# Moving waits and casts in the steps of a mixture-of-experts stage (graph layer, attention and feed-forward on one core)

**Trace summary.** How to read it: one execution, slowest core, us unless ns; L and a number is a source line. 1 busy time by engine, 2 the same in 40 slices (tenths; PEclk the granted TensorE clock), 3 DMA queues, 4 the chain that set the end, 5 groups by cost and what they waited for, 6 DMA issues and landing times.

```text
span 2999.7 us, 42070 instructions
## 1 busy us (share of the span) xinstructions
PE 2816.5 (94%) x14756; PEld 2313.1 (77%) x14756; DVE 2372.0 (79%) x2957; ACT 1799.7 (60%) x2509; POOL 67.8 (2%) x74
## 2 busy tenths in 40 slices
PE   9999999999899989999999989998999899989998
PEld 8878988777777767777777777777777777767777
DVE  8766369888788878887888878887888788888888
ACT  7632225666666666665666656666666566666664
POOL 0100000000000000000000000000000000000001
PEclk9999999999999999999999999999999999999999
DMA  3111124766666656666666566666666666656676
GB/s 108 36 56 57 57 71 140 235 201 201 208 210 206 207 189 202 199 209 211 200 199 207 186 194 210 203 207 201 207 206 211 209 203 211 204 185 201 205 241 230
DMA packets 270286, 549.14 MB, mean 183 GB/s; under 512 B 16673, under 2 KB 82465, under 8 KB 269927
## 3 DMA queue, kind: packets, MB, share of 16 engines
q1 hardware_dynamic: 265954, 532.11, 53.9%
q0 software_dynamic: 3936, 14.06, 1.5%
q10 hardware_dynamic: 162, 0.08, 0.0%
HBM read 537.49 MB, written 8.70 MB: 182 GB/s over the span
## 4 chain that ended last, share of the span: by engine, by line
PE 73%; DVE 20%; issue 5%; ACT 2%; DMA 0%; ACTq 0%; DVEq 0%; SPq 0%
PE ps L2163 19%; PE ps L2167 19%; PE ps L2166 19%; DVE c_lo L1631 12%; DVE resid L1731 4%; PE ps L1927 3%; PE ps L1964 2%; PE ps L1966 2%; PE ps L1965 2%; ACT c_hi L871 1%; DVE r_h L1660 1%; PE ps L2055 1%; PE ps L2053 1%; PE ps L2054 1%; PE ps L2214 1%
## 5 line engine op out<-in xcount | busy, mean ns | idle before, releaser
L1631 DVE TENSOR_TENSOR c_lo<-raw,c_hi 128x1024 fp32r<-128x1024 f32 x892 | 1057.6, 1217 | 331.9 <-ACT c_hi L871 331.7
L871 ACT CAST c_hi<-raw 128x1024 fp32r<-128x1024 f32 x892 | 912.9, 1048 | 259.3 <-PE ps L2167 80.8
L2163 PE MATMUL ps<-tok_hi,c_hi 128*128 128x314 f32 x1792 | 559.9, 312 | 20.6 <-ACT eout L960 20.6
L2166 PE MATMUL ps<-tok_lo,c_hi 128*128 128x314 f32 x1792 | 557.3, 311 | 0.0
L2167 PE MATMUL ps<-tok_hi,c_lo 128*128 128x314 f32 x1792 | 557.2, 311 | 0.0
L2163 PE MATMUL ps<-c_hi,xgT_hi 128*97 128x512 f32 x1024 | 406.6, 397 | 22.1 <-issue 22.1
L2167 PE MATMUL ps<-c_hi,xgT_lo 128*97 128x512 f32 x1024 | 403.3, 394 | 0.0
L2166 PE MATMUL ps<-c_lo,xgT_hi 128*97 128x512 f32 x1024 | 403.1, 394 | 0.0
L2163 PEld LDWEIGHTS ps<-tok_hi,c_hi 128*128 128x128 f32 x1792 | 344.9, 192 | 24.3 <-ACT eout L960 22.7
L2166 PEld LDWEIGHTS ps<-tok_lo,c_hi 128*128 128x128 f32 x1792 | 345.1, 193 | 1.1
L2167 PEld LDWEIGHTS ps<-tok_hi,c_lo 128*128 128x128 f32 x1792 | 343.4, 192 | 0.0
(11 more groups left out here) (286 smaller groups left out, 4152.7 us busy)
## 6 DMA issues: line engine op xcount, KB each, us to landing
raw<-in_L_ffn_rg SPq DMA_DIRECT2D x256, 512.0 KB, 6.4
raw<-in_L_ffn_ru SPq DMA_DIRECT2D x256, 512.0 KB, 4.0
raw<-in_L_ffn_rd SPq DMA_DIRECT2D x256, 512.0 KB, 4.5
raw<-in_L_ffn_sg SPq DMA_DIRECT2D x64, 512.0 KB, 6.5
raw<-in_L_ffn_su SPq DMA_DIRECT2D x64, 512.0 KB, 6.4
raw<-in_L_ffn_sd SPq DMA_DIRECT2D x64, 512.0 KB, 7.3
wl<-in_L_mix_w_qkv SPq DMA_DIRECT2D x6, 2048.0 KB, 8.1
wl<-in_L_gnn_W SPq DMA_DIRECT2D x2, 2048.0 KB, 22.2
```

The costliest lines, as they stand in the source:

```text
L871: nc.scalar.copy(c_hi[u % RING][:], raw_at_(q, r)[:]).then_inc(sem("hi_done"), 1 + (U - order.units) * (u == order.units - 1))
L1631: V.tensor_tensor(c_lo[u % RING][:], raw_at_(q, r)[:], c_hi[u % RING][:].bitcast(F32), ALU.subtract).then_inc(sem("lo_done"), 1 + (U - ord ...
L2163: m = MM(out_, l_hi, r_hi, start=first, stop=False, skip_group_check=skip)
L2166: MM(out_, l_hi, r_lo, start=False, stop=False, skip_group_check=skip)
```

**Old kernel.**

| what | value |
|---|---|
| time, median of 3 runs | 2999.4 us (2997.05 to 3000.64) |
| the profiled execution's own time | 3001.31 us |
| its span in the profile | 2999.7 us |
| TensorE matmul (PE) busy | 2816.5 us, 94% |
| VectorE (DVE) busy | 2372.0 us, 79% |
| ScalarE (ACT) busy | 1799.7 us, 60% |
| DMA, share of 16 engines, hardware queue | 53.9% |
| chain that ended last | PE 73%, DVE 20%, issue 5%, ACT 2% |

**Task.**

```python
xg = xf[dispatch]                                   # 8 experts x 97 tokens x 1024
gate = jax.nn.silu(jnp.einsum('ech,ehi->eci', xg, rg))
up = jnp.einsum('ech,ehi->eci', xg, ru)
eout = jnp.einsum('eci,eih->ech', gate * up, rd)
...
shared = jax.nn.silu(x @ sg) * (x @ su) @ sd
return shared + SCALE * routed.reshape(b, s, h)
```

**Patch.** On TensorE, the first products of the shared down ask for the split of the plain tokens alone; the wait for the split pair sums stands ahead of the first product that uses them. On ScalarE, the casts of units 19 and 20 go ahead of the first two bank copies, that of unit 21 ahead of the last four, and that of unit 29 behind the cast of the turned half 0. On VectorE, the splits of units 20 and 21 go ahead of adds, and the product for the second inner half (`routed_inner(1)`) goes from behind the split of unit 32 to behind that of unit 29, the low part of its turn from behind unit 34 to behind unit 31. In the first step of an expert, the turn of its tokens goes from ahead of the seven products to inside them, half by half, through one PSUM bank for both halves, and its casts and splits move accordingly.

```diff
-        self.x_bank = (X0 + 3, A0 + 1) if sd_units == 4 else (A0, A0 + 1)
+        self.x_bank = (A0 + 1, A0 + 1) if sd_units == 4 else (A0, A0 + 1)
...
ScalarE, step:
             hi(1)
-            if q == 0:
-                tokens_hi(0)
-                tokens_hi(1)
             hi(2)
...
             seed(1, TO_B)
+            if q == 0:
+                tokens_hi(0)
             hi(5)
             hi(6)
             hi(7)
             keep_e7(0)
+            if q == 0:
+                tokens_hi(1)
             keep_e7(1)
...
             hi(18)
+            hi(19)
+            hi(20)
             down_seed(0)
             down_seed(1)
-            hi(19)
             last_out(0)
             last_out(1)
-            down_seed(2)
-            down_seed(3)
-            hi(20)
-            down_seed(4)
-            down_seed(5)
-            for u in range(21, 27):
+            hi(21)
+            for n in range(2, 6):
+                down_seed(n)
+            for u in range(22, 27):
                 hi(u)
...
             silu_routed(1)
-            hi(29)
             turned_hi(0)
-            for u in range(30, 35):
+            for u in range(29, 35):
                 hi(u)
             turned_hi(1)
...
VectorE, factors and step:
                 lo(order.s + F_S3)
-                if tokens:
-                    tokens_lo(0)
-                    tokens_lo(1)
                 sums(F_S2)
...
                 lo(order.s + F_A22)
+                if tokens:
+                    tokens_lo(0)
                 lo(order.s + F_S4)
...
             for u in range(7, 12):
                 lo(u)
+                if q == 0 and u == 7:
+                    tokens_lo(1)
...
             lo(19)
+            lo(20)
             p7_add(0)
             p7_add(1)
-            lo(20)
+            lo(21)
             for p in range(2):
                 down_add(DOWN_B[p], (D_P2A, D_P2B)[p], 2 * p, 0, 1 if p else 3)
-            lo(21)
...
             turned_lo(0)
-            for u in range(29, 33):
+            lo(29)
+            routed_inner(1)
+            lo(30)
+            lo(31)
+            turned_lo(1)
+            for u in range(32, 35):
                 lo(u)
-            routed_inner(1)
-            lo(33)
-            lo(34)
-            turned_lo(1)
...
TensorE, shared_down_products:
-                pe.wait_ge(sem("sh_ready"), count(e, q, 3, 3 + ONE))
+                pe.wait_ge(sem("sh_ready"), count(e, q, 3, 2 + ONE))
                 split(s0)
...
                 split(s2)
+                pe.wait_ge(sem("sh_ready"), count(e, q, 3, 3 + ONE))
                 for p in range(2):
...
TensorE, step:
+            product(0, F_A11)
+            pe.wait_ge(sem("rd_added"), count(e, q, 2, 1))
+            product(1, F_A11)
             if q == 0:
-                turn_expert()
-            for i in order.seq:
-                if i == F_S3 and q == 0:
-                    pe.wait_ge(sem("xgT_ready"), e * 2 + 1)
+                turn_expert((0,))
+                product(0, F_S3)
+                product(0, F_S2)
+                pe.wait_ge(sem("xgT_ready"), e * 2 + 1)
+                turn_expert((1,))
+                product(0, F_A12)
+                pe.wait_ge(sem("xgT_ready"), e * 2 + 2)
+                for i in (F_S3, F_S2, F_A12):
+                    product(1, i)
+            else:
+                for i in (F_S3, F_S2, F_A12):
+                    product(0, i)
+                    product(1, i)
+            for i in (F_S1, F_A22, F_S4):
                 product(0, i)
-                if i == F_A11:
-                    pe.wait_ge(sem("rd_added"), count(e, q, 2, 1))
-                if i == F_S3 and q == 0:
-                    pe.wait_ge(sem("xgT_ready"), e * 2 + 2)
                 product(1, i)
```

More of the change, by code:

```diff
@@ L2216, in turn_inner, with turn_expert @@
                 m.then_inc(sem("t_done"), 1)
-            def turn_expert():
+            def turn_expert(halves=(0, 1)):
                 pe.wait_ge(sem("xg_in"), e * 16 + 16)
                 pe.wait_ge(sem("tlo_done"), count(e, q, 2, ONE))
-                for half in range(2):
+                for half in halves:
                     for k in range(4):
```

**Outcome.** Faster: a run takes 4.0% less time than it did.

The changed kernel takes 2879.96 us (median of 4 runs, 2873.95 to 2885.78) against 3000.02 us for the kernel before on the same chip: a ratio of 0.9596, 95% interval 0.9567 to 0.9624, or 120 us less. Its profiled execution took 2882.55 us.

What follows compares the result with a forecast made beforehand. TensorE was taken to bound the steps, VectorE next; 49 + 15 + 61 + 20 + 16 = 161 us, less some 20 for new waits, gave 141 us off: 2858 us, range 2818 to 2912.

Steps and rivals of the forecast that it cites:

- What bounds the steps: In the steps: TensorE sets the time, standing still 87 us in a 1,200 us stretch, nearly all at waits the change touches.
- The pair sums, 49 us: Shared down: TensorE's wait of 1.62 us a step for the split pair sums goes, 49 us in 30 steps.
- The casts of units 19 to 21, 15 us: Behind the shared down: earlier casts feed VectorE sooner and save two thirds of TensorE's 22 us wait, 15 us.
- The second inner half, 61 us and 20 us for the clock: Second inner half: product 3.5 us earlier ends TensorE's 2.04 us wait, 61 us; faster matmuls behind it, 20 us.
- The slow matmuls: Behind the second inner half's wait: matmuls average 419 ns against 397, 33 us in 30 steps, of which 20 counted.
- The expert's tokens, 16 us: Experts' first steps: waits of 4.7 us each, 33 us in seven; half counted, 16 us, as low parts come late.
- 20 us for new waits: Whole kernel: a shorter step leaves VectorE less room, so some 20 us is taken off for waits that come up anew.
- The prediction's way to the other side: Tail of each step: late token splits and VectorE falling behind bring new 5 us waits, 3010 us; slower given 0.03.

**Why the prediction held as a sum and not in its parts.**

The predicted 2858 us, range 2818 to 2912, holds the 2880 measured. But the sum of 161 us less 20 came out near 120 because two terms of it were far off in opposite directions; that the total lay in the range is luck in that respect. In the order in which they were measured, the casts took 85 us off, the pair sums and the tokens together 93 more, and the second inner half gave 59 back: about 119 us.

- **What bounds the steps.** The prediction said that TensorE's waits in the steps set the time. That holds: idle time of TensorE fell by 103.4 of the 118.8 us that the span lost.
- **The pair sums, 49 us.** The mechanism held and the size nearly so: with this one wait for the split of the pair sums put back, TensorE stood still 49.1 us more at it, and the kernel took 38 us longer.
- **The casts of units 19 to 21, 15 us.** This term was mis-sized, and these casts are the largest single cause of the measured gain. The prediction counted only TensorE's wait behind the shared down. Moved alone in the kernel before, these casts, with their splits on VectorE, took 85 us off (2998.83 to 2913.74 us): the wait behind the shared down went, and the wait at the turn of the second inner half fell from 62.8 to 21.6 us, since VectorE no longer stood for casts that came behind ScalarE's bank copies and needed 2.33 us less up to that half in one step. The slow matmuls behind that wait went with it: 397 ns on average instead of 419, and 23.8 us less busy time. The pair sums and the token turn, added to these casts, bring the kernel to 2821.15 us, 93 us less, where the prediction had 65 for the two: TensorE's idle time fell by 69.1 us (121.4 to 52.3) and its busy time by 25.1 us, the mean granted clock rising from 0.990 to 0.998. The prediction counted slow clock at the second inner half alone.
- **The second inner half, 61 us and 20 us for the clock.** This step failed: "VectorE ran four casts, 4.62 us, in front of the product; now one, so 3.5 us earlier, more than the wait." (The four are splits, which VectorE does.) The step left out when the inputs of the product are ready: its new place comes before TensorE's gate and up products end, and VectorE, in order, then waits, 0.70 us for them and 0.62 us for the cast of the turned half in one step, 40.1 us in 30 steps. All behind it comes later, up to the sum that two casts of ScalarE wait for, and the copy of `eout` stands behind those casts. So TensorE's wait left the turn, where the earlier casts had already brought it down to 21.8 us, and 62.5 us stand at the copy, over 30 steps. With this part alone put back the kernel is 59 us faster, 2821.15 us: what was counted as 81 us of gain is 59 us of loss beside the earlier casts. Whether the new place of the product or that of the low part of the turn does it stays open. With the copy put ahead of the two casts instead, the kernel takes 2797.31 us, and the 62.5 us are gone.
- **The slow matmuls.** They were taken to go with the wait at the turn, for 20 us. They left the turn and came up at the new wait: behind 1.98 us of idle time at the copy of `eout` the granted clock was 0.50 for some 3.3 us, as it had been behind a wait of 2.03 us at the turn, and the mean granted clock stayed (0.985 before, 0.984 after). With the copy ahead of the two casts the kernel lost 44.6 us of idle time and 39.9 us of busy time.
- **The expert's tokens, 16 us.** With their turn put back ahead of the products the kernel took 26 us longer; the size was low. The feared waits for the low parts of the tokens inside the products came to 0.4 us.
- **20 us for new waits.** The one new wait was named in general, not found: 41.9 us more at the copy of `eout` (20.6 to 62.5), and the shared products' slow matmuls besides. The prediction's way to the other side, VectorE so late in the tail of each step that new waits of 5 us a step come up, was the right kind of thing at the wrong size and for another reason: 2.1 us a step, from the moved inner half and not from the tokens.

Put back one by one, the three useful parts cost 48 (casts), 38 (pair sums) and 26 us (tokens), and the harmful one gives 59 back; they do not add up to 120, and need not: the casts and the move of the second inner half act on the same wait at the turn, and alone in the kernel before the casts are worth 85 us.

The Trainium skill (Perfetto Trace Analysis, "Optimization Strategy") advises to find the gaps of the engine, see which semaphore blocks it, and make that dependency start sooner. The runs bear it out for one gap of two: done for the copy of `eout`, it took 83 us off; done for the turn, beside the earlier casts, it traded 21.8 us there for 62.5 us at that copy.

**What to carry to other kernels.**

When a wait is to go by moving the operation that ends it ahead in an engine's in-order list, compare the new place with the time at which that operation's own inputs are ready: too early a place makes an engine that works in order stand still (VectorE 1.3 us a step here), and whatever it feeds behind it pays. Look first for what makes that engine late at all, here bank copies ahead of casts; ending that took one wait away and two thirds of another. And follow the list on to the next thing that the bottleneck asks for, as the copy behind two casts.

**What was not expected of the hardware.**

A wait of 2 us on TensorE could cost nearly as much again afterwards: 1.98 us of idle time, then some 3.3 us at a granted clock of 0.50. In the changed kernel this came with 24 of 29 such waits. With the wait for the pair sums put back, waits of the same length at the same copy had it 13 times of 29, and the mean granted clock was 0.992 instead of 0.984; what decides it is not shown. Waits of 0.67 us, in the kernel with the second inner half put back, and of 1.62 us, at the shared down in the kernel before, were followed by a clock of 1.00 in every step. The kernel with the second inner half put back had 33.5 us less busy time of TensorE than the changed one with the same matmuls.
